# Long cross attentions of a four-layer program: scores from one product of 96 stacked rows per head pair

**Profiler page.** One profiled execution on the slowest core, in us unless ns is written; L12 is line 12 of the kernel. 1 busy time (PEld: TensorE's weight loads), 2 busy tenths in 40 slices (PEclk: granted clock), 3 DMA queues, 4 the chain that ended last, 5 costly groups with the idle time before them and its releaser, 6 DMA issues.

```text
span 2800.4 us, 47631 instructions
## 1 busy us (share of the span) xinstructions
PE 2503.0 (89%) x19582; PEld 1895.0 (68%) x19582; DVE 1614.0 (58%) x3283; ACT 1171.8 (42%) x1943; POOL 296.6 (11%) x265
## 2 busy tenths in 40 slices
PE   6999999789888877869889999978997999999768
PEld 4788888545445466558678888856995777777435
DVE  6665664263463446457677777655665666666342
ACT  3333333123233222332256666633443666666421
POOL 1221111000000000110221111010003111111000
PEclk9999999989899889979999999988998999999779
DMA  3000000101001011022010100011211010000232
GB/s 123 24 24 24 24 24 31 67 16 51 22 30 52 0 57 46 24 92 101 29 47 26 48 26 25 2 61 61 91 46 48 25 49 25 25 25 2 66 123 98
DMA packets 74637, 124.74 MB, mean 45 GB/s; under 512 B 5652, under 2 KB 56118, under 8 KB 74423
## 3 DMA queue, kind: packets, MB, share of 16 engines
q1 hardware_dynamic: 74424, 121.69, 12.7%
HBM read 121.16 MB, written 0.52 MB: 43 GB/s over the span
## 4 chain that ended last, share of the span: by engine, by line
PE 61%; issue 16%; DVE 14%; ACT 4%; DVEq 3%; POOL 1%; DMA 1%; POOLq 0%; SPq 0%; ACTq 0%
PE ps L1369 7%; PE ps L870 7%; PE ps L1346 5%; PE ps L888 5%; PE ps L855 4%; PE ps L813 3%; PE ps L856 3%; PE ps L243 2%; PE ps L839 2%; PE ps L251 2%; PE ps L1740 2%; PE ps L366 2%; PE ps L830 1%; PE ps L1357 1%; DVE w L1145 1%
## 5 line engine op out<-in xcount | busy, mean ns | idle before, releaser
L870 PE MATMUL ps<-consts,w 128*128 128x128 f32 (+1 forms) x1664 | 279.3, 281 | 29.8 <-ACT w L1074 14.9
L1137 DVE TENSOR_REDUCE scratch<-ps 128x1 f32<-128x512 f32 (+1 forms) x512 | 261.9, 567 | 41.9 <-PE ps L856 39.1
L1074 ACT ACTIVATE w<-ps 128x512 f32<-128x512 f32 x256 | 153.0, 598 | 274.4 <-PE ps L870 274.4
L1079 ACT ACTIVATE w<-ps,scratch 128x512 f32<-128x512 f32 (+1 forms) x384 | 256.2, 704 | 24.8 <-DVE scratch L1139 18.4
L1145 DVE COPY w<-ps 128x512 f32<-128x512 f32 (+1 forms) x256 | 125.0, 488 | 229.9 <-PE ps L870 229.2
L366 PE MATMUL ps<-rounded 128*128 128x512 f32 x984 | 236.2, 398 | 18.2 <-DVEq L482 14.1
L870 PEld LDWEIGHTS ps<-consts,w 128*128 128x128 f32 (+1 forms) x1664 | 195.3, 140 | 78.1 <-issue 36.6
L366 PEld LDWEIGHTS ps<-rounded 128*128 128x128 f32 x984 | 186.3, 192 | 61.7 <-DVEq L482 14.2
L1369 PE MATMUL ps<-scratch 128*128 128x256 f32 (+2 forms) x896 | 205.4, 383 | 0.0
L855 PE MATMUL ps<-rounded,hT_rounded 128*128 128x512 f32 (+1 forms) x512 | 201.8, 394 | 2.9 <-POOL rounded L1001 2.4
L813 PE MATMUL ps<-rounded 128*128 128x512 f32 (+1 forms) x768 | 190.0, 386 | 10.6 <-DVE rounded L1116 10.6
(11 more groups left out here) (365 smaller groups left out, 4222.7 us busy)
## 6 DMA issues: line engine op xcount, KB each, us to landing
scratch<-in_ctxT SPq DMA_DIRECT2D x32, 801.0 KB, 5.7
w<-in_w_l SPq DMA_DIRECT2D x16, 1024.0 KB, 7.6
scratch<-in_ctx SPq DMA_DIRECT2D x24, 512.0 KB, 5.2
w<-in_w_l SPq DMA_DIRECT2D x16, 512.0 KB, 4.4
w<-in_w_l SPq DMA_DIRECT2D x27, 256.0 KB, 3.0
scratch<-in_w_l SPq DMA_DIRECT2D x6, 1024.0 KB, 13.1
w<-in_fc_w SPq DMA_DIRECT2D x8, 512.0 KB, 4.6
w<-in_mproj_w SPq DMA_DIRECT2D x4, 1024.0 KB, 7.6
```

The costliest lines, as they stand in the source:

```text
L870: ins = pe.transpose(ps[0:n, 4, i * P:(i + 1) * P], self.p[J % 2][:, kt * P:kt * P + n], ident)
L1079: act.activation(self.p[J % 2][:, a:z], ps[:, 0:4, :].rearrange("p a b -> p (a b)")[:, a:z], ACT.Exp, bias=self.st[:, J % 2:J % 2 + 1]).th ...
L1137: dve.tensor_reduce(part[:, c:c + 1], bank(c, self.WIDTHS[c]), AX.X, ALU.max)
```

**Timings so far.**

| what | value |
|---|---|
| time, median of 3 runs | 2802.33 us (2801.17 to 2802.48) |
| the profiled execution: time, span | 2802.26 us, 2800.4 us |
| PE, DVE, ACT, POOL busy over the span | 2503.0, 1614.0, 1171.8, 296.6 us |
| shared stage, about 1382 to 1857 us: PE, DVE, ACT, POOL busy in 1620 to 1720 us | 98.16, 73.85, 67.65, 19.36 of 100 us |
| biased stage, about 2115 to 2645 us: the same in 2370 to 2480 us | 104.15, 75.09, 68.80, 19.71 of 110 us |
| granted TensorE clock in both stretches | 1.00 of full speed |
| units (maxima of 65 keys) in 1620 to 1727 us, and in 2400 to 2520 us | 16 and 16 |

**Computes.**

```python
# third layer: keys and values are one projection
x = x + _L2_xattn_ref(_layernorm(x, axis=-1), ctx_1024, ctx_1024, L2_xattn_Wq, L2_xattn_Wo)
...
# fourth layer: x + _L3_xattn_ref(_layernorm(x), ctx_1024, ctx_1024, Wq, bq, Wk, bk, Wv, bv, Wo, bo)
# Both, for each batch and head h:
#   q = heads(x_norm @ Wq.T [+ bq]);  k = heads(ctx @ Wk.T [+ bk]);  v = heads(ctx @ Wv.T [+ bv])
#   (third layer: Wk = Wv = Wq)
#   y = softmax(q @ k.T * 16 ** -0.5) @ v;  output = concat_heads(y) @ Wo.T [+ bo]
```

**Modification.** Each head pair now has its own 96 rows of keys, three blocks of 32: high, low, high; the queries stand against them as high, high, low. A chunk of scores is then one matmul. ScalarE copies a chunk of keys once in fp32; GpSimd rounds it and writes the two high blocks in groups of 32 partitions (four heads' pairs, two blocks, one more copy); VectorE writes the low block in four operations of 32 partitions in place of two of 64. For the first half batch VectorE writes the third block too. The queries' parts go through DRAM to reach the rows, and GpSimd spreads them by head. In the shared stage the values come from transposes of the fp32 copy, where eight matmuls against a constant added high and low parts; the values are moved ahead of the keys on TensorE. The biased stage cuts the keys 402, 400, 400, 400. The context is loaded by chunks, key chunks are computed one slot earlier, and the start of a stage is reordered.

```diff
+                widths = (CHUNK, CHUNK, CHUNK, W - 3 * CHUNK) if shared else (402, 400, 400, 400)
+                self.cuts = [(sum(widths[:c]), w) for c, w in enumerate(widths)]
...
-                k = (b, 1, j) if j < 4 else (b + 1, 0, j - 4)
+                k = (b, 1, j + 1) if j < 3 else (b + 1, 0, j - 3) if j < 7 else (b + 1, 1, 0)
                 if self.shared:
-                    return k, [(b, (3, 4, 5, 6, 7)[j]) if j < 5 else (b + 1, j - 5)]
-                v = ([(b, 5), (b, 6)], [], [], [(b + 1, 0)], [(b + 1, 1)], [(b + 1, 2)], [(b + 1, 3)], [(b + 1, 4)])[j]
-                return k, v
-
-
+                    return k, [(b, j + 3) if j < 5 else (b + 1, j - 5)]
...
-                    m, c = i // 4, i % 4
-                    pe.wait_ge(self.k_lo, 8 * self.U(b) + i + 1)
-                    pe.wait_ge(self.halves_ready, 1)
-                    for a, kt in enumerate(self.TURNS[c]):
+                    pe.wait_ge(self.k_hi, 8 * self.U(b) + i + 1)
+                    for a, kt in enumerate(self.TURNS[i % 4]):
                         n = self.TILES[kt]
-                        for quad in range(2):
-                            ins = pe.matmul(ps[0:n, into, a * P + quad * 64:a * P + quad * 64 + 64],
-                                            self.stacks[:, 2 * m + quad, kt * P:kt * P + n], self.halves,
-                                            start=True, stop=True)
+                        ins = pe.transpose(ps[0:n, into, a * P:(a + 1) * P], self.kept[i % 2][:, a * P:a * P + n], ident)
                     ins.then_inc(self.v_psum, 1)
                     return
+                pe.wait_ge(self.x_lo, 4 * self.U(b) + self.slice_of(min(256 * i + 255, KEYS - 1)) + 1)
...
             def pe_scores(self, pe, b, j, which):
-                J, m, pair = self.J(b, j), j // 4, j % 4
+
+                J, m = self.J(b, j), j // 4
                 for c in which:
+                    a, w = self.span(c)
                     if J:
                         pe.wait_ge(self.exp_done, 3 * J - 2 + min(c, 2))
-                    if pair == 0:
-                        pe.wait_ge(self.k_lo, 8 * self.U(b) + 4 * m + c + 1)
-                        pe.wait_ge(self.qbd_ready, 2 * self.U(b) + m + 1)
-                    a, w = self.span(c, "k")
-                    quad, at = 2 * m + pair // 2, (pair % 2) * 2 * S
-                    keys = self.stacks[:, quad, a:a + w]
-                    pe.matmul(bank(c, w), self.q_all[:, quad, at:at + 2 * S], keys, start=True, stop=False)
-                    pe.matmul(bank(c, w), self.q_low[:, quad, at:at + 2 * S], keys, start=False, stop=True)\
-                        .then_inc(self.s_psum, 1)
+                    if j % 4 == 0:
+                        n = self.K(b, m, self.slice_of(a + w - 1))
+                        pe.wait_ge(self.k_stacked, n + 1)
+                        pe.wait_ge(self.k_lo, n + 1)
+                        pe.wait_ge(self.q_blocks, 2 * self.U(b) + m + 1)
+                    pe.matmul(bank(c, w), self.q_all[0:self.ROWS, j, :], self.stacks[0:self.ROWS, j, a:a + w],
+                              start=True, stop=True).then_inc(self.s_psum, 1)
 
             def pe_turn(self, pe, J, turns):
                 for c in turns:
...
                             self.pe_turn(pe, J - 1, (0,))
                         self.pe_scores(pe, b, j, (1, 2, 3))
+                        for vb, i in v:
+                            if vb < B:
+                                pe.wait_ge(self.v_kept, self.nv(vb) + i)
+                                self.pe_v(pe, vb, i, 5)
                         if later:
                             self.pe_turn(pe, J - 1, (1,))
                         if j == 1 and b:
                             self.pe_rows(pe, b - 1)
                         if k[0] < B:
-                            pe.wait_ge(self.k_lo, 8 * self.U(k[0]) + 4 * k[1] + k[2])
+                            pe.wait_ge(self.k_lo, self.K(*k))
                             self.pe_k(pe, *k, 7)
                         if later:
                             self.pe_turn(pe, J - 1, (2,))
-                        for vb, i in v:
-                            if vb < B:
-                                pe.wait_ge(self.v_kept, self.nv(vb) + i)
-                                self.pe_v(pe, vb, i, 5)
-                        if later:
-                            self.pe_pv(pe, *done, range(0, 8))
+                            self.pe_pv(pe, *before, range(0, 8))
                             self.pe_turn(pe, J - 1, (3,))
-                            self.pe_pv(pe, *done, range(8, KT))
+                            self.pe_pv(pe, *before, range(8, KT))
                 last = self.J(B, 0)
...
+            def sp_q(self, sp, b, m):
+
+                group = 2 * self.U(b) + m
+                if group:
+                    sp.wait_ge(self.q_blocks, group)
+                if not b:
+                    sp.wait_ge(self.q_ready, 2 * self.order + m + 1)
+                    for i, part in enumerate(("hi", "lo")):
+                        sp.dma_start(self.q_dram[i, :, m, :], own(self.q[part])[:, m, :]).then_inc(self.q_moved, 16)
+                    sp.wait_ge(self.q_moved, self.q_count(b, m) - self.MOVED)
+                for block, i in enumerate((0, 0, 1)):
+                    sp.dma_start(self.q_rows[32 * block:32 * block + 32, :, :],
+                                 self.q_dram[i, :, m, b * S:(b + 1) * S].rearrange("(i d) q -> d i q", i=4))\
+                        .then_inc(self.q_moved, 16)
+
...
+            def early(self, b, m):
+
+                return b == 0 and m == 0
+
+            def pool_k(self, pool, b, m, c):
+
+                a, w = self.cuts[c]
+                n = self.K(b, m, c)
+                pool.wait_ge(self.k_kept, n + 1)
+                if n >= 2:
+                    pool.wait_ge(self.k_lo, n - 1)
+                pool.tensor_copy(self.high[n % 2][:, 0:w], self.kept[n % 2][:, 0:w]).then_inc(self.k_hi, 1)
+                for block in (0,) if self.early(b, m) else (0, 2):
+                    pool.drain()
+                    for i in range(4):
+                        ins = pool.tensor_copy(self.stacks[32 * block:32 * block + 32, 4 * m + i, a:a + w],
+                                               self.kept[n % 2][32 * i:32 * i + 32, 0:w])
+                ins.then_inc(self.k_stacked, 1)
+                pool.drain()
 
...
             def pool_q(self, pool, b, m):
+                pool.wait_ge(self.q_moved, self.q_count(b, m))
                 if b:
                     pool.wait_ge(self.s_psum, 4 * self.J(b - 1, 4 * m + 4))
-                quads = slice(2 * m, 2 * m + 2)
-                shape = [P, 2, 4, S]
-                q = own(self.q["hi"])[:, quads, b * S:(b + 1) * S].unsqueeze(2).to_broadcast(shape)
-                pool.tensor_tensor(self.q_all[:, quads, :].rearrange("p a (h q) -> p a h q", h=4), q,
-                                   const("head_of4").unsqueeze(1).unsqueeze(3).to_broadcast(shape), ALU.mult)
-                for i in range(2):
-                    quad = 2 * m + i
-                    q = own(self.q["lo"])[:, quad, b * S:(b + 1) * S].unsqueeze(1).to_broadcast([P, 4, S])
-                    ins = pool.tensor_tensor(self.q_low[:, quad, :].rearrange("p (h q) -> p h q", h=4), q,
-                                             const(("head_of4_top", "head_of4_end")[i]).unsqueeze(2)
-                                             .to_broadcast([P, 4, S]), ALU.mult)
-                ins.then_inc(self.qbd_ready, 1)
+                else:
+                    pool.wait_ge(self.q_psum, 2 * self.order + 2)
+                shape = [self.ROWS, 4, 2, S]
+                pool.tensor_tensor(self.q_all[0:self.ROWS, 4 * m:4 * m + 4, :].rearrange("p j (h q) -> p j h q", h=2),
+                                   self.q_rows[0:self.ROWS, :, :].unsqueeze(2).to_broadcast(shape),
+                                   const("head_of2", self.ROWS).unsqueeze(1).unsqueeze(3).to_broadcast(shape),
+                                   ALU.mult).then_inc(self.q_blocks, 1)
 
             def pool(self, pool, s):
                 pool.wait_ge(stage_done, s)
-                for v, heads in zip(self.v, self.heads):
...
             def act_k(self, act, b, m, c, at):
-                a, w = self.span(c, "k")
-                act.wait_ge(self.k_psum, 8 * self.U(b) + 4 * m + c + 1)
-                for half in range(2):
-                    rows_ = slice(64 * half, 64 * half + 64)
-                    o, i = self.stacks[rows_, 2 * m + half, a:a + w], ps[rows_, at, 0:w]
-                    if self.biased:
-                        ins = act.activation(o, i, ACT.Identity, bias=cols[rows_, self.bk(m)])
-                    else:
-                        ins = act.activation(o, i, ACT.Copy)
-                ins.then_inc(self.k_hi, 1)
+                a, w = self.cuts[c]
+                n = self.K(b, m, c)
+                act.wait_ge(self.k_psum, n + 1)
```

(163 more changed lines are left out.)

158 lines of the change are left out of this document (75 added, 83 removed).

**After the run.** Change in run time: +2.6%.

The changed kernel takes 2876.89 us (median of 4 runs, 2863.87 to 2884.46) against 2801.75 us: the ratio is 1.026, 95% interval 1.023 to 1.029, about 75 us slower.

A forecast was written before the change was run, and what follows sets the result against it. TensorE set the unit, but a nearly equal loop through VectorE, ScalarE and GpSimd would lengthen and bound it. Shared units +25 us, biased -20 to -25, late GpSimd +15 to 20, starts little changed: 2815 us, range 2750 to 2890.

The forecast's parts named there:

- TensorE's saving: Score matmuls, about 0.8 us a unit; value transposes, about 0.3 in the shared stage; alone 70 us shared, 50 biased.
- a second loop: Maxima, exponentials, ScalarE's key copy, VectorE's low parts, next maxima: 6.7 us before the change, nearly as long as TensorE's unit.
- the stage starts: The work at the start of each stage, claimed to change little.
- The 7.5: Predicted loop time for a 512 chunk after the change, about 7.5 us or a little more against 6.7.
- GpSimd coming late to the rounding: GpSimd's copies, where VectorE slows them, delay the rounding in half of the units: some 15 to 20 us more in all.
- The shared units: Units of the shared stage, expected at about 7.1 us: 25 us slower in 64 units.
- the biased ones: Units of the biased stage, with 400 columns, expected at 7.1 to 7.2 us: 20 to 25 us faster.

**Why the prediction was right about the direction and low by 62 us.**

The prediction said slower, 2815 us within 2750 to 2890; the time is 2876.9, so 75 us were lost where 13 were forecast. Its argument was that TensorE's saving would not arrive, because a second loop, nearly as long, would get longer. The runs bear that out. The size was off, because the loop's growth cost more in units that hold other VectorE work, the clock had no term and the stage starts were put at next to nothing.

**The main cause.** VectorE's order in a unit (maxima, context, copies, low parts of a key chunk, next maxima) closes a loop through ScalarE's exponentials and key copy and GpSimd's rounding. The change lengthened it: the low parts of a 512 chunk take four operations of 32 partitions, 2.79 us, where two of 64 took 1.39, and GpSimd's rounding (0.61) stands in between. The loop was predicted at about 7.5 us for a 512 chunk and 7.1 to 7.2 for 400 columns; the plain units, those with nothing else in the loop, measure 7.56 and 7.25. With two of the four operations left out after the first batch the kernel took 2775.5 us, 101 below the change and 26 below the kernel before, and the plain unit fell to 6.2. With the rounding moved to ScalarE's copy it took 2813.5, and the unit fell by 0.67. That the loop sets the pace of the plain unit is shown by these two runs, not argued. The Trainium skill (VectorE: DVE Perf Modes, "Why `tensor_reduce` can't reduce along partition axis") says that each of VectorE's 128 partition lanes is a pipeline of its own along the free dimension; the rows agree: 32 partitions of 512 columns take 0.70 us, 64 took 0.69, so narrower operations cost as much each.

**The 7.5 does not follow from the terms given for it.** They were a loop of 6.7 us before the change, 0.6 us less for ScalarE's copies, 0.65 more for the rounding and 1.4 more for the low parts: 8.1 to 8.2 us, not 7.5. The step left unsaid is that the 6.7 held about 0.65 us in which VectorE waited for TensorE's products and transposes, and that these waits go when TensorE has time to spare. In the kernel before:

```profile
1628.17 0.69 DVE L1137 TENSOR_REDUCE scratch<-ps 128x1 f32<-128x512 f32 x1 [0.56 <-PE ps L856]
1629.08 1.42 DVE L1137 TENSOR_REDUCE scratch<-ps 128x1 f32<-128x512 f32 x3 [0.21 <-PE ps L856]
...
1631.92 1.19 ACT L1040 ACTIVATE rounded<-ps 64x512 fp32r<-64x512 f32 x2
...
1633.18 0.29 DVE L1145 COPY w<-ps 65x128 f32<-65x128 f32 x1 [0.48 <-PE ps L870]
1633.50 1.39 DVE L1130 TENSOR_TENSOR rounded<-ps,rounded 64x512 fp32r<-64x512 f32 x2
```

The maxima take 2.33 us here where four in a row take 2.02, and the low parts begin 0.39 us behind ScalarE's copy, after a transpose copy that waited for TensorE. Without these waits the loop was about 6.1 us, so it was TensorE that set the 6.7; with the 1.45 us put in it comes to 7.5. The forecast's 2815 also stands a little under the sum of its own terms (2802, +25, -20 to -25, +15 to +20: 2817 to 2827 us).

**TensorE's saving.** It was sized at 0.8 us a unit by the scores and 0.3 by the values, 70 and 50 us if TensorE alone set the pace. The work did leave TensorE (65 us less busy) and came back as idle time: 84 of 460 us in the shared stage, where it had been 10 of 415. With every score product issued twice the kernel took only 23.6 us more, against about 100 if TensorE had set the pace.

**GpSimd.** The prediction allowed 15 to 20 us for GpSimd coming late to the rounding. With its eight copies of a chunk left out after the first batch the kernel took 2856.9 us, 20.0 less (give or take about 13), and the plain unit did not move. The number fits, but in part by luck: in the biased stage GpSimd came late only in batches in which the clock had fallen, and not in the one where it held. The profile's chain of waits names GpSimd with 14% and its queue with 7%; it passes through the copies because the rounding stands behind them in one queue, and most of that chain is work with slack.

**The terms that were mis-sized.** The shared units were put at +25 us and came to +41.6; the biased ones at -20 to -25 and came to +8.4, with the 15 to 20 us for GpSimd on top of both; the stage starts "change little" and came to +2.3 and +7.1. Of a batch's eight units, numbered 0 to 7, six of 7.56 and two of 4.97 would make a shared batch 55.3 us, 1.6 more than before; it took 59.1 to 60.3. The rest is in units 0 to 3:

- Unit 1 also divides the last batch's rows and makes a low part of the context on VectorE. It took 7.61 us before and takes 9.1 to 9.2 now in the shared stage, so the loop's 1.45 us more arrives there in full; in the biased stage it went from 7.56 to 8.4, where the forecast had every unit at 7.1 to 7.2. With the context work moved by one unit it took 7.7, but unit 3 grew, and the kernel's 2868.8 us is no clear gain.
- The granted clock fell from 1.00 to 0.93 and 0.95 over the two stages; before, TensorE was idle for 10 of 415 and 26 of 464 us in them. Half-clock stretches stand behind several of TensorE's new waits, of 0.9 to 1.6 us, but not behind all: the plain units of the shared stage wait up to 1.2 us at once, and the same wait of 0.94 us stands in unit 1 of two biased batches, with the clock held behind it in one and fallen in the other. In the biased stage a batch takes 59.2 us where the clock held, 0.7 less than before (the forecast had 2.5 to 3 less, without the longer unit 1), and 61.4 to 63.1 in the five batches behind it where it did not, so that the gain became a loss.
- The start of the biased stage has VectorE write the third block of key rows for the first four chunks (1.5 to 3.3 us each, L1250), and TensorE waits for VectorE there, 1.4 to 5.8 us at a time; this is read from the trace and wasn't tried by itself, nor were the queries' way through DRAM and the new order of the start.

Put together, as an estimate from these batches: with the clock nearly held and no late GpSimd a shared batch took 57.6 us, 3.9 more than before (two batches of the run without GpSimd's copies), and a biased one 59.2, 0.7 less. Over eight batches each that is about 26 of the 62 us that the profiled execution lost; the stage starts are 9, and late GpSimd and lower clock together are the rest, some 26 to 27. So the loop alone ate TensorE's whole saving and cost some 26 us more. How the rest divides stays open: what the clock costs where it falls is shown once, in the run without GpSimd's copies, where two units of the same work took 12.5 us at full clock and 14.9 to 15.0 with the first of them at half clock; but no run kept the clock up by itself, and what brings it down in one batch and not in the next is not known. Nor do the traces say why the other three executions took 11 to 21 us more than the profiled one; their mean granted clock was lower (0.911 to 0.914 against 0.917).

The Trainium skill (TensorE: Matmul & The Clock Gate, "What's actually happening") gives the clock two states, half and full, set by how busy the engine has been; the trace agrees on the two states, with 0.50 granted from 2334.2 to 2340.9 us and 1.00 from 2341 to 2395.5. The prediction had no term for the clock.

**What to carry to other kernels.**

Before work is taken from the busiest engine, follow the loop that runs through the others in program order and add up what the change puts into it: here 1.4 and 0.65 us more on VectorE and GpSimd, less 0.6 on ScalarE, outweighed 1.1 us saved on TensorE, because the loop (6.1 us without its waits) was nearly as long as TensorE's unit of 6.7. Take the waits for the relieved engine out of the loop before adding to it, and add up separately the units that hold more work. Splitting an operation by partitions multiplied its time (2.79 against 1.39 us); an engine's share of the chain that ended last was no measure of what it would give back, and a run that left its work out settled that (21% of the chain, 0.7% of the time). Behind some of the waits given to TensorE the granted clock fell, and its next products were slower; behind others of the same length it did not, so a forecast should give such waits a range.

**What the runs showed of the hardware.**

GpSimd's copy of 32 partitions by 512 columns takes 0.65 us, its copy of 128 partitions by 512 takes 0.61: fewer partitions saved nothing there either. VectorE's low parts, which read the accumulators and one operand in SBUF, run beside GpSimd's copies at full speed: four take 2.79 us, 0.70 each, where the kernel before took 0.69 with GpSimd idle. Its context low part, with both operands in SBUF, does not: it took 1.46 us beside GpSimd's rounding, which took 1.23 in place of 0.61; in most units of the kernel before it took 1.22.

```profile
1670.48 1.46 DVE L1232 TENSOR_TENSOR cross_rounded<-scratch,cross_rounded 128x1024 fp32r<-128x1024 f32 x1
...
1671.18 1.23 POOL L1072 CAST w_all_rounded<-w_all 128x512 fp32r<-128x512 f32 x1 [0.32 <-ACT w_all L1146]
```

The Trainium skill (SBUF — State Buffer, "Who interferes with whom") says that a VectorE instruction contends with GpSimd's reads when both of its inputs are in SBUF, and not with one; the trace agrees with both halves.
